# Two edge sorts of a four-layer GNN kernel: done in pieces inside two other stages

### What does this kernel compute?

```python
edge_index = jnp.stack([src, dst])                 # 25000 edges, sorted by dst; 100000 nodes, 64 columns
x = _layernorm(x + _L0_gnn_ref(x, edge_index, edge_attr_32, ...))   # messages by a two-layer MLP
x = _layernorm(x + _L1_gnn_ref(x, ..., src, dst))                   # attention over edges, 4 heads
x = _layernorm(x + _L2_gnn_ref(edge_index, x))                      # sum of x[dst] at src
x = _layernorm(x + _L3_gnn_ref(x, node_vec, src, dst, ...))         # three graph convolutions

def _L0_gnn_ref(...):
    msg_in = jnp.concatenate([x[src], x[dst], edge_attr], axis=-1)
    messages = _mlp(msg_in, msg_w1, msg_b1, msg_w2, msg_b2)
    agg = jax.ops.segment_sum(messages, dst, num_segments=N)
    out = _mlp(jnp.concatenate([x, agg], axis=-1), upd_w1, upd_b1, upd_w2, upd_b2)
    h = x + jax.nn.silu(out)
    return layer_norm(h) * ln_g + ln_b

def _L1_gnn_ref(...):
    score = jnp.exp(jnp.clip(jnp.sum(k[src] * q[dst], axis=-1) / SCALE, -5.0, 5.0))
    wv = jax.ops.segment_sum(v[src] * score[..., None], dst, num_segments=n)
    z = jax.ops.segment_sum(score, dst, num_segments=n)
    h = feats @ Wf + bf + (wv / (z[..., None] + 1.0)).reshape(n, OH) @ Wo + bo
    return h + layer_norm(h) * gamma + beta
```

### Which lines change?

`sort_edges` is gone. A short block, `prepare`, loads the constants that the front needs first; the others follow one or two at a time from the front's loop. The sort by destination is a generator in the front's VectorE program, which does one piece of up to 8 exchange steps in each step of the message loop, between the variance and `add_h`; TensorE transposes its words in PSUM columns that the messages leave free, and GpSimd and ScalarE wait for its tables before the slot update. The sort by source moves from the attention into the slot update, and is now two sorts in the same kind of pieces: one back into edge order, then, with keys loaded from `src`, one by source. The slot update's loops run from -2, with the transpose of chunk n+2, the hidden layer and output of n+1, the products of n and the row scaling of n-2 in one turn; `x_and_sum` has three buffers in place of two, `rec` five in place of four, and the scatter follows the gather by 6 chunks, not 4. In the attention `queries` moves ahead of `products_src`.

```diff
--- before.py
+++ after.py
...
+def prepare(nc, g):
+
+
+    with nc.Block() as block:
+        constants = g["constants"]
+
+        @block.sync
+        def _(sp):
+            constants.early(sp, 0)
+            sp.wait_ge(constants.early_loaded[0], constants.n_early[0])
+
+        @block.scalar
+        def _(act):
+            constants.early(act, 1)
+            act.wait_ge(constants.early_loaded[1], constants.n_early[1])
...
-def sort_edges(nc, g):
-
...
-            constants.zero(dve)
-            dve.wait_ge(s_keys, 32)
-            dve.wait_ge(s_ids, 1)
-            pack_words(dve, link, bufs[0][:, :].bitcast(I32), keys[:, :], ids[:, :], tmp)
-            dve.wait_ge(s_const, 16)
-            for _ in sort_words(dve, link, bufs, signs, pT, s_turn, s_turned, sem("turn_copied"), LOGS * LOGS):
-                pass
...
-    EB, RB, XB, OB = 3, 4, 3, 4
-    LAG = 4
+    EB, RB, XB, OB = 3, 5, 3, 4
+    LAG = 6
+    BUDGET = 8
...
-        xa = sb("x_and_sum", [P, 2, CW])
+        xa = sb("x_and_sum", [P, 3, CW])
...
+            def sort_by_dst():
+                dve.wait_ge(s_keys, 32)
+                dve.wait_ge(s_ids, 1)
+                pack_words(dve, link, bufs[0][:, :].bitcast(I32), keys[:, :], ids[:, :], tmp)
+                dve.wait_ge(s_signs, 16)
+                yield from sort_words(dve, link, bufs, signs, pSort, s_turn, s_turned, s_read, BUDGET)
+                dve.sem_inc(s_wr, 1)
...
+                yield False
+                yield False
+                yield False
...
+                link(dve.tensor_tensor(start[:, :], start[:, :], ids[:, :], ALU.mult))
...
+                dve.sem_inc(s_scan, 1)
+                yield True
+                dve.wait_ge(s_lasts, 1)
+                link(dve.tensor_copy(lasts[:, :, :].rearrange("a k p -> a (k p)"), pSort[0:1, 0:2 * P]))
...
+                    dve.wait_ge(s_cols, n + 1)
+                    to, what = columns(g[name][:, :], pSort)
+                    link(dve.tensor_copy(to, what))
+                    dve.sem_inc(s_read, 1)
+                link(dve.tensor_scalar(g["last_slot"][:, :], g["scat_dst"][:, :], FAR, None, ALU.is_lt))
+                dve.sem_inc(s_tables, 1)
...
+            def sort_by_src():
+                link(dve.memset(keys[:, :], PADKEY))
...
+                link(dve.tensor_scalar(tmp[:, 0, :], low[:, :], 256, None, ALU.add))
+                link(dve.tensor_scalar(tmp[:, 1, :], tmp[:, 0, :], IDB, None, ALU.logical_shift_left))
+                link(dve.tensor_tensor(w, tmp[:, 1, :], nxt[:, :], ALU.bitwise_or))
+                yield from sort_words(dve, link, bufs, signs, pSort2, s_turn_e, s_turned_e, s_read_e, BUDGET)
+                link(dve.tensor_scalar(low[:, :], w, (1 << IDB) - 1, None, ALU.bitwise_and))
+                dve.wait_ge(s_keys_s, 32)
+                pack_words(dve, link, w, keys[:, :], low[:, :], tmp)
+                yield False
+                yield from sort_words(dve, link, bufs, signs, pSort2, s_turn_s, s_turned_s, s_read_s, BUDGET)
+                dve.sem_inc(s_wr_s, 1)
...
+                link(dve.tensor_scalar(low[:, :], w, (1 << IDB) - 1, None, ALU.bitwise_and))
...
+                link(dve.tensor_copy(to, what))
+                yield False
+                yield False
+                dve.wait_ge(s_next_s, 16)
...
+            sorting, steps = sort_by_dst(), []
+            for n in range(-1, STEPS + 1):
+                if n >= 0:
+                    sum_squares_d(n)
+                    root_d.variance(dve)
+                if next(sorting, False):
+                    asked.append(n)
+                steps.append(n)
...
+            sorting, steps = sort_by_src(), []
+            for n in range(-2, CHUNKS + 2):
+                if 0 <= n - 1 <= CHUNKS:
+                    sum_squares_r(n - 1)
+                    root_r.variance(dve)
+                if next(sorting, False):
+                    asked_r.append(n)
+                steps.append(n)
+                if chunk(n + 2):
+                    scan(n + 2)
+                if 0 <= n - 1 <= CHUNKS:
+                    root_r.inverse(dve, n)
+                if chunk(n - 1):
+                    scale_r(n - 1)
+                    sum_zr(n - 1)
+                if chunk(n - 2):
+                    finish_rows(n - 2)
+                if chunk(n + 1):
+                    add_hr(n + 1)
+            assert next(sorting, None) is None
...
+            pool.wait_ge(s_tables, 1)
...
                 if c >= 1:
                     pe.wait_ge(put_m, c)
+                if slots > 0:
+                    pe.wait_ge(s_read, slots)
...
+            sorting = sort_by_dst()
             for n in range(-1, STEPS):
+                slots = len([m for m in asked if m < n])
                 if chunk(n + 1):
...
+                if n in asked:
+                    pe.wait_ge(put_m, min(n + 2, CHUNKS))
+                    next(sorting)
                 if tile(n + 1):
                     centre_d(n + 1, 1)
 
...
-            for c in range(CHUNKS):
-                turn_rec(c)
-                hidden_r(c)
-                out_r_(c)
-                products_r(c)
+            sorting = sort_by_src()
+            for n in range(-2, CHUNKS + 2):
+                if chunk(n + 1):
+                    hidden_r(n + 1)
+                if chunk(n + 2):
+                    turn_rec(n + 2)
+                if chunk(n):
+                    products_r(n)
+                if chunk(n + 1):
+                    out_r_(n + 1)
+                if n in asked_r:
+                    pe.wait_ge(act_d, 2 * STEPS)
+                    next(sorting)
 
...
-            for n in range(-1, CHUNKS + 1):
...
+            act.wait_ge(s_tables, 1)
+            for n in range(-2, CHUNKS + 2):
                 if chunk(n + 1):
                     rectify_r(n + 1)
+                if chunk(n + 2):
+                    copy_x(n + 2)
+                    keep_columns(n + 2)
+                if 0 <= n - 1 <= CHUNKS:
+                    root_r.root(act, n)
+                if chunk(n + 1):
                     weigh_r(n + 1)
+                if chunk(n - 1):
+                    place_slot(n - 1)
+                    square_zr(n - 1)
                 if chunk(n):
-                    place_slot(n)
-                    square_zr(n)
-                if chunk(n + 1):
-                    square_hr(n + 1)
...
-            for n in range(-1, CHUNKS + 1):
-                if n >= 0:
-                    sum_squares_r(n)
-                    root_r.variance(dve)
-                if chunk(n + 1):
-                    scan(n + 1)
-                if n >= 0:
-                    root_r.inverse(dve, n + 1)
-                if chunk(n - 1):
-                    finish_rows(n - 1)
-                if chunk(n):
-                    scale_r(n)
-                if chunk(n + 1):
-                    add_hr(n + 1)
-                if chunk(n):
-                    sum_zr(n)
+                    square_hr(n)
+
+
 def centre_rows(dve, setup, out, table, total):
...
                                      wmix[:, :, :].rearrange("p k h -> p (k h)"), start=False, stop=t % 2 == 1)
                 last.then_inc(ownp_r, 1)
 
-            order = turn_buffers()
-            words = 0
             for n in range(FIRST, LAST):
                 if chunk(n + 1):
                     score(n + 1)
                 if chunk(n):
                     back(n)
                 if chunk(n + 3):
-                    turn(n + 3, n)
...
+                    turn(n + 3)
+                if chunk(n + 2):
+                    queries(n + 2)
                 if chunk(n):
                     products_src(n)
                     turn_w(n)
                 if chunk(n + 2):
                     keys_and_values(n + 2)
-                    queries(n + 2)
                 if chunk(n):
                     products_own(n)
-                if asked(n - 1):
-                    pe.wait_ge(s_turn, words + 1)
-                    done = min(max(n + 4, 0), CHUNKS)
-                    if done > 0:
-                        pe.wait_ge(xs_r, done)
-                        pe.wait_ge(own_r, done)
-                    turn_words(pe, pT, bufs[order[words]], ident[:, :], s_word)
-                    words += 1
-            pe.wait_ge(s_out2, 1)
-            for k in range(2):
-                for b in range(2):
-                    last = pe.transpose(pT[:, (2 * k + b) * P:(2 * k + b + 1) * P], out2[:, k, b * P:(b + 1) * P], ident[:, :])
-            last.then_inc(s_cols, 1)
 
         @block.scalar
         def _(act):
...
-                if n - FIRST < len(pauses) + 1 and next(sorting, None) is None:
-                    dve.sem_inc(s_wr, 1)
-            w = bufs[0][:, :].bitcast(I32)
-            unpack_keys(dve, link, keys[:, :], w, tmp)
...
```

(187 more changed lines are left out.)

539 lines of the change are left out of this document (224 added, 315 removed).

### What does the profiler show before the change?

One profiled execution on the slowest core, in us unless ns is written; L12 is line 12 of the kernel. 1 busy time (PEld: TensorE's weight loads), 2 busy tenths in 40 slices (PEclk: granted clock), 3 DMA queues, 4 the chain that ended last, 5 costly groups with the idle time before them and its releaser, 6 DMA issues. The chain is left out here.

```text
span 4394.9 us, 42803 instructions
## 1 busy us (share of the span) xinstructions
PE 2553.0 (58%) x12343; PEld 1821.7 (41%) x12343; DVE 2659.4 (61%) x5557; ACT 1521.2 (35%) x2672; POOL 2533.1 (58%) x2554
## 2 busy tenths in 40 slices
PE   0577777776666664777788577777122225532332
PEld 0354555554333332454455466666122224432221
DVE  7344444444333334888888477677699987843333
ACT  0355555553444442444455244443122222200000
POOL 0344444442666665355565577775777747767777
PEclk9899999997555555777777799999555555555555
DMA  1244444443111112122222244332676756621111
GB/s 30 72 154 155 152 147 154 149 149 124 51 50 52 50 51 70 47 62 63 64 74 58 87 125 124 120 120 93 209 238 229 237 190 208 212 63 37 38 37 30
DMA packets 256250, 480.97 MB, mean 109 GB/s; under 512 B 94704, under 2 KB 142064, under 8 KB 242962
## 3 DMA queue, kind: packets, MB, share of 16 engines
q1 hardware_dynamic: 170064, 376.50, 25.1%
q0 software_dynamic: 81536, 100.77, 9.9%
q10 hardware_dynamic: 4418, 0.97, 0.1%
HBM read 276.10 MB, written 204.95 MB: 109 GB/s over the span
## 5 line engine op out<-in xcount | busy, mean ns | idle before, releaser
L2031 POOL DMA_INDIRECT h_rows<-H,src_row x392 | 375.4, 958 | 175.8 <-issue 106.1
L664 POOL DMA_INDIRECT ends<-in_norm_x,dst_edge x196 | 188.4, 961 | 441.9 <-DMA messages<-ends 395.8
L2075 PE MATMUL pT<-ident,h_scaled 128*64 128x128 f32 x392 | 104.1, 421 | 428.7 <-DVE h_scaled L2229 428.6
L1249 POOL DMA_INDIRECT XA<-x_rows,scat_down_x x196 | 195.8, 999 | 252.1 <-DVE x_rows L1554 197.7
L690 POOL DMA_INDIRECT T<-x_rows,scat_dst x196 | 213.4, 1089 | 213.4 <-DVE x_rows L1069 167.0
L2089 PE MATMUL pW<-w_biased,running 65*128 65x64 f32 x1176 | 278.0, 418 | 47.3 <-DVE running L2221 44.5
L1684 POOL DMA_INDIRECT XA<-sum_rows,scat_src x196 | 226.6, 1156 | 127.2 <-ACT sum_rows L1793 80.8
L2089 PEld LDWEIGHTS pW<-w_biased,running 65*128 65x128 f32 x1176 | 265.3, 331 | 83.3 <-DVE running L2221 80.7
L2075 PE MATMUL pT<-ident,x_src 128*64 128x128 f32 x196 | 52.0, 421 | 396.6 <-DVE x_src L2248 396.6
L2229 DVE TENSOR_TENSOR h_scaled<-h_rows,pR 128x256 f32<-128x256 f32 x98 | 40.3, 411 | 351.9 <-DMA h_rows<-H,src_row 351.9
L990 DVE TENSOR_TENSOR h_turned<-x_turned,silu_d 128x512 f32<-128x512 f32 x100 | 69.5, 695 | 300.0 <-ACT silu_d L870 300.0
(11 more groups left out here) (399 smaller groups left out, 8060.8 us busy)
## 6 DMA issues: line engine op xcount, KB each, us to landing
XA<-fill_tile SPq DMA_DIRECT2D x50, 1024.0 KB
x_and_sum<-XA SPq DMA_DIRECT2D x50, 1024.0 KB, 4.8
T<-y SPq DMA_DIRECT2D x50, 528.0 KB
x_tile<-T SPq DMA_DIRECT2D x50, 528.0 KB
x_turned<-in_x_turned SPq DMA_DIRECT2D x50, 512.0 KB
X2B<-y SPq DMA_DIRECT2D x50, 512.0 KB
x_dense<-X2B SPq DMA_DIRECT2D x50, 512.0 KB, 6.2
out<-y SPq DMA_DIRECT2D x50, 512.0 KB, 4.9
```

Of the source, the lines that this page charges most:

```text
L664: pool.indirect_dma_start(ends[:, b, t, ND:XS], None, g["in"]["norm_x"], bass.IndirectOffsetOnAxis(g["dst_edge"][:, col], 0)).then_inc(got ...
L1249: pool.indirect_dma_start(halves(g["XA2"]), bass.IndirectOffsetOnAxis(g["scat_down_x"][:, col], 0), xr[:, b, t, :], None, bounds_check=2 * ...
L2031: pool.indirect_dma_start(hs[:, b, t, :], None, H12[k], bass.IndirectOffsetOnAxis(g["src_row"][:, col], 0)).then_inc(got_h[k][b], 16)
L2075: last = pe.transpose(pT[m % 2][0:H, t * P:(t + 1) * P], src[:, c % 2, t, :], g["ident"][:, :])
```

### How fast was the old version?

| | us |
| --- | --- |
| median of three runs | 4402.51 (4397.17 to 4407.57) |
| the profiled execution, its own time | 4396.7 |
| its span in the trace | 4394.9 |

### What was expected?

Each stage had its own limit: VectorE's serial sort, its gap in the message loop, GpSimd in the slot update, sort pieces in the attention. 4402 - 118 + 15 - 100 - 93 = 4106, given as 4110 us, range 4040 to 4190.

### Faster or slower?

Run time went down by 6.7%.

The changed kernel takes 4108.12 us (median of 4 runs, 4101.97 to 4120.83) against 4403.91 us for the kernel before on the same chip: a ratio of 0.9334, 95% interval 0.9306 to 0.9361. The span of the profiled execution fell from 4394.9 to 4100.2 us, by 294.7 us.

The account below looks back on a forecast made before the run.

Parts of the forecast that it names:

- The sort in series: Start of the kernel: VectorE sorts alone until 130 us; only 12 us of constant loading stays, so about 118 us go.
- The pieces in the message loop: Message loop: pieces of 4.6 us fill VectorE's idle 4.56 us before `add_h`; transposes and longer pieces give back about 15 us.
- The slot update: Slot update: spread over four chunks, 12.9 us a chunk falls to 10.8, limited by GpSimd; 49 chunks save about 100 us.
- The attention: Attention: without sort pieces, steps fall from 14.8 to 11.9 us, saving about 93 us.
- the reordered `queries`: Attention: moving `queries` was expected to matter little; no size was given.
- the price of a sort piece: Attention: each of the 32 steps that held a sort piece saves 2.9 us, about 93 us.
- The rival forecast: Message and slot loops: 35 and 43 pieces add about 430 us, overlap brings nothing, about 4620 us; chance of slower 0.03.

### Why was the prediction right in the sum and off in two of its terms?

The forecast was 4110 us in a range of 4040 to 4190; 4108 us were measured. That the total is so near is luck: two terms missed by 32 and 42 us in opposite directions.

**The sort in series (forecast -118, measured -121).** Before, the front began at 133 us, after everything of the sort; now its first gather is issued at 11.9 us. With all pieces of the sort done ahead of the message loop again, and all else as changed, the kernel took 4217.7 us, 110 more than 4108.1. The reading was right: nothing ran beside that sort.

**The pieces in the message loop (forecast +15, measured +4).** VectorE had 4.56 us of idle time before `add_h`. A piece with 8 exchange steps ran from 244.95 to 250.24 us, 5.3 us, and delayed `add_h` by little. The transposes on TensorE and the longer pieces, put at 15 us together, did not lengthen the loop by that much: the stretch took 900.9 us, and 896.8, 897.2 and 900.3 in three kernels whose loop held no piece.

**The slot update (forecast -100, measured -132).** The mechanism was right: before, TensorE took each chunk through the whole chain, and GpSimd waited 81.9 of 400 us for the rows to scatter; with four chunks under way it waits 2.7 us and is full at 10.5 us for the eight transfers of a chunk. The size was off. The forecast put 10.8 us on each of 49 chunks, since VectorE with its sort pieces came near the same load. In the trace GpSimd is equally busy with VectorE at 21.8 and at 12.1 of 25 us, so the pieces do not slow a chunk; and the scatters came every (1470.2 - 991.9) / 48 = 10.0 us, against (1719.9 - 1101.8) / 48 = 12.9 before, since the last six chunks' scatters have no gathers beside them. Those 2.9 us in each of 48 are 140 us; against them stands a later first scatter, 79 us behind the first gather of records in place of 72. The kernel before with this overlap alone took 4263.8 us against 4399.0, 135 us less; with only more buffers and a longer lag between gather and scatter it took 4402.3, nothing. So the gain is the overlap, not the sorts that moved in, and not the depth by itself. The first scatter comes 66.5 us behind the first gather with the overlap alone; that the pieces account for the other 12 us is likely but not shown.

**The attention (forecast -93, measured -51).** This is the term that failed, in two of its steps: the reordered `queries`, which the forecast held to matter little, and the price of a sort piece, which it put at 2.9 us in 32 steps. With the old order of `queries` put back the kernel took 4070.5 us, 38 less than the changed one. The attention, from its first gather to the first of the next stage, was 738.5 us before, 687.6 in the changed kernel and 658.3 (2136.3 - 1478.0) with the old order: 80 us of the 93 are there once the order is undone, and its steps take 11.84 us, as forecast (11.9). The other 13 us are the price of a piece: TensorE's timeline of the kernel before has 30 steps with a piece, from 1779.2 to 2214.0 us, 14.5 us each, and the first 30 steps with the old order and no pieces take 12.05 (1525.2 to 1886.7), so a piece cost 2.4 us and not 2.9, in 30 steps and not 32. That is 73 us; 7 more came from the rest of the stage. What the order costs is a pair of products over 64 partitions each, which run together in 2.08 us on the two halves of TensorE's rows when they stand side by side, and in 2.07 us each when they stand apart, all at a granted clock of 0.50. With the pair broken and nothing moved the kernel took 4186.7 us, 116 more than 4070.5, and each of 48 steps 2.0 us more. The changed order breaks it as well, and pays only 38 us, because the early `queries` shortens the steps otherwise where the clock is at its lower level for a part of them: mostly 13.6 to 13.9 us against 15.1 with the broken pair and the old order, at mean clocks of 0.64 to 0.68. At the full granted clock the steps take 10.6 us in both, with VectorE busy 10.0 of them. TensorE is busy 371 of 400 us in the changed kernel against 328 with the old order, at a mean clock of 0.72 against 0.78. How much of the 38 us is the pair itself and how much the clock that goes with the busier engine is not separated.

**The rival forecast, that the pieces add in full to the loops they lie in and the overlap brings nothing** (430 us more, a time of 4620 us), is refuted: the sort by destination, worth 110 us alone ahead of the loop, made the message loop 4 us longer in pieces, and the pieces beside the slot update left GpSimd's rate as it was.

**The main cause of the outcome.** The 295 us are the sort taken out of series (121 us), the slot update brought from a chain-bound 12.9 us a chunk to GpSimd's own rate (132 us) and the attention freed of its sort pieces (51 us, where the new order of `queries` holds back another 30), 305 us together, less 10 us that the other stretches lost.

### What carries over to other kernels?

Read for each stage which engine stands idle ahead of which instruction, and put serial work of that length exactly there: 5.3 us in a gap of 4.6 cost almost nothing. The loop here in which no engine was full was bound by its chain, and the floor to forecast after an overlap is the fullest engine with its issue gaps, here eight indirect transfers at 1.31 us each. Before moving a matmul within TensorE's stream, look whether it shares its time with its neighbour: the two products here, on disjoint halves of the partitions, took one product's time as neighbours (2.08 us) and two with other products between them. And look at a stage's steps one by one before taking a price from a mean: 27 chunks counted in 400 us gave 2.9 us for a piece that cost 2.4.

### What did the runs show of the hardware?

- Two fp32 products of 64 partitions and 512 columns, on partitions 0 to 63 and 64 to 127, started within 0.01 us of each other and ended together after 2.08 us, at a granted clock of 0.50; the same product over 128 partitions behind a 64-partition one started only when that had ended, and the two took 4.08 us, at the same clock. No tile position is written in the kernel, and breaking the pair cost 116 us.
- GpSimd's indirect DMA issue is a rate of its own: 1.0 us and a gap of 0.30 us each, whether VectorE was busy for 21.8 or 12.1 of 25 us.
- The same loop of the changed kernel had steps of 10.56 us where the granted clock was 1.00 (1800.34 to 1810.90 us) and of 13.8 us where its mean was 0.66 (1681.25 to 1695.04 us), with a mean of 0.72 over 1600 to 2000 us, the clock going back and forth between its two levels, 2.4 and 1.2 GHz. The step at 1.00 is not TensorE's: VectorE is busy 10.02 of its 10.56 us.
